# Exponentials of the query-major scores: written to an SBUF buffer in place of their PSUM tile

## What was changed

In the steps from the second batch on, the exponential reads the PSUM tile and writes all its 128x1024 results to `attn_ch`. Before the first tile of a step ScalarE waits until the previous step's projections have been added; before each later one it waits until the exponential before it has counted up `exp_done`, as both write the same buffer. The four steps of the first batch stay as they were.

```diff
@@ -847,9 +847,14 @@
                     if m is not None and t == FC2_HIGH_AT:
                         fc2_high(m)
                     moved_out(t)
-                    dst = place(units, "score", t)
+                    src = place(units, "score", t)
+                    dst = src if m is None else attn_ch
+                    if m is not None and t == 0:
+                        act.wait_ge(proj_added, TT * n)
+                    elif m is not None:
+                        act.wait_ge(exp_done, 2 * TILES * n + t)
                     act.wait_ge(neg_max_ready, TILES * n + t + 1)
-                    nc.scalar.activation(dst[:, :], dst[:, :], ACT.Exp, bias=neg_max[:, t:t + 1],
+                    nc.scalar.activation(dst[:, :], src[:, :], ACT.Exp, bias=neg_max[:, t:t + 1],
                                          accum_out=den[:, t:t + 1]).then_inc(exp_done, 1)
```

## The program it belongs to

```python
mod = silu(c) @ ada_w.T + ada_b            # shifts, scales and gates
h = modulate(layernorm(x), shift_msa, scale_msa)
q, k, v = split_heads(h @ qkv_w.T + qkv_b)
attn = where(mask, q @ k.T * HD ** -0.5, -1e9)
attn = softmax(attn) @ v
x = x + gate_msa * (attn @ proj_w.T + proj_b)
h = modulate(layernorm(x), shift_mlp, scale_mlp)
x = x + gate_mlp * (gelu(h @ fc1_w.T + fc1_b) @ fc2_w.T + fc2_b)
```

## Where the time went without the edit

| | |
|---|---|
| time, median of 3 runs | 2237.89 us (2236.91 to 2243.18) |
| the profiled execution: own time / span | 2240.41 / 2238.5 us |
| TensorE matmul busy | 2112.1 us (94%) |
| ScalarE busy | 1415.2 us (63%) |
| VectorE busy | 1175.9 us (53%) |
| row maxima, L1135, 512 of them | 610.7 us, mean 1219 ns |
| query-major exponentials, L852, 512 | 557.3 us, mean 1089 ns |
| key-major exponentials, L866, 512 | 492.7 us, mean 1022 ns |
| TensorE's score matmuls L1483 waiting for L852, 1011 to 1985 us (weight loads / matmuls) | 43.8 / 14.0 us |

### Its profile

The page is one execution under the profiler, slowest core; times in us unless marked ns, Lnnn a source line. Parts: engine busy times, 40 slices in busy tenths (PEclk is TensorE's granted clock), DMA queues, the critical chain, the costliest instruction groups (busy, mean ns, idle before and its releaser), DMA issues.

```text
span 2238.5 us, 24630 instructions
## 1 busy us (share of the span) xinstructions
PE 2112.1 (94%) x8800; PEld 1255.8 (56%) x8800; DVE 1175.9 (53%) x1670; ACT 1415.2 (63%) x1994; POOL 576.6 (26%) x433
## 2 busy tenths in 40 slices
PE   7899988999999999999999999999999999997998
PEld 5444435365564746556374565736556474655777
DVE  4747638374372736658263464847527262564324
ACT  3688888588384766868557384868828476485111
POOL 1301100170212213433120311156121121344432
PEclk9989999999999999999999999999999999999999
DMA  4803110341303014161320303145030300412111
GB/s 159 245 16 77 40 39 1 117 124 58 71 26 89 24 40 118 39 189 48 94 58 21 73 22 92 67 116 158 21 71 25 89 23 25 132 39 80 38 57 37
DMA packets 56577, 160.02 MB, mean 71 GB/s; under 512 B 8451, under 2 KB 11027, under 8 KB 51619
## 3 DMA queue, kind: packets, MB, share of 16 engines
q1 hardware_dynamic: 56486, 158.82, 24.5%
HBM read 92.64 MB, written 14.70 MB: 48 GB/s over the span
## 4 chain that ended last, share of the span: by engine, by line
PE 75%; DVE 11%; ACT 9%; issue 4%; POOL 1%; DMA 0%; SPq 0%; ACTq 0%; DVEq 0%
PE tail L1278 12%; PE tail L1241 12%; PE tail L1421 11%; PE pair L1497 11%; PE pair L1271 7%; PE pair L1483 7%; DVE neg_max L1135 7%; PE pair L1241 4%; ACT probs L866 3%; PE pair L1301 3%; ACT pair L852 3%; PE tail L1264 2%; DVE attn_acc L1035 1%; POOL h_lo L612 1%; ACT x_next L730 1%
## 5 line engine op out<-in xcount | busy, mean ns | idle before, releaser
L1135 DVE TENSOR_REDUCE neg_max<-pair 128x1 f32<-128x1024 f32 x512 | 610.7, 1219 | 55.0 <-PE pair L1483 42.3
L852 ACT ACTIVATE pair<-pair,neg_max 128x1024 f32<-128x1024 f32 x512 | 557.3, 1089 | 120.4 <-DVE neg_max L1135 110.4
L866 ACT ACTIVATE probs<-pair 128x1024 f32<-128x1024 f32 x512 | 492.7, 1022 | 84.9 <-PE pair L1497 45.8
L1483 PE MATMUL pair<-k_st,q_st 97*128 97x512 f32 x896 | 334.8, 456 | 27.5 <-ACT pair L852 21.5
L1497 PE MATMUL pair<-q_st,k_st 99*128 99x512 f32 x896 | 287.6, 441 | 16.7 <-ACT probs L866 16.1
L1421 PE MATMUL tail<-probs,v_tok 128*32 128x512 f32 x2048 | 276.2, 618 | 2.3 <-ACT probs L866 2.3
L1497 PEld LDWEIGHTS pair<-q_st,k_st 99*128 99x128 f32 x896 | 154.1, 196 | 210.2 <-ACT probs L866 148.2
L597 POOL TENSOR_TENSOR w_lo<-w_raw,w_hi 128x512 fp32r<-128x512 f32 x112 | 140.0, 1282 | 467.1 <-DVE fc_bias L1017 413.6
L1483 PEld LDWEIGHTS pair<-k_st,q_st 97*128 97x128 f32 x896 | 165.8, 192 | 145.3 <-ACT pair L852 81.2
L605 POOL TENSOR_TENSOR u_lo<-u_full,u_hi 128x512 fp32r<-128x512 f32 x128 | 168.0, 1319 | 219.1 <-DVE u_hi L1023 219.1
L1023 DVE CAST u_hi<-u_full 128x512 fp32r<-128x512 f32 x128 | 77.4, 611 | 273.2 <-ACT u_full L747 227.8
(11 more groups left out here) (136 smaller groups left out, 2675.5 us busy)
## 6 DMA issues: line engine op xcount, KB each, us to landing
w_raw<-in_wfc SPq DMA_DIRECT2D x16, 1026.0 KB, 5.1
w_raw<-in_wfc SPq DMA_DIRECT2D x16, 1024.0 KB, 4.9
q_st<-q_hi SPq DMA_DIRECT2D x112, 128.0 KB, 2.4
k_st<-k_hi SPq DMA_DIRECT2D x112, 128.0 KB, 2.4
w_qkv<-in_wqkv SPq DMA_DIRECT2D x17, 769.5 KB, 4.4
x_next<-in_x SPq DMA_DIRECT2D x4, 2048.0 KB, 8.6
attn_acc<-in_x SPq DMA_DIRECT2D x4, 2048.0 KB, 10.1
mlp_acc<-in_fc_b SPq DMA_DIRECT2D x4, 2048.0 KB, 16.5
```

Source lines behind the costliest of these rows:

```text
L852: nc.scalar.activation(dst[:, :], dst[:, :], ACT.Exp, bias=neg_max[:, t:t + 1], accum_out=den[:, t:t + 1]).then_inc(exp_done, 1)
L866: nc.scalar.activation(probs[:, (kt % 2) * HG + h, :], place(units, "key", j)[:, :], ACT.Exp).then_inc(exp_done, 1)
L1135: nc.vector.tensor_reduce(neg_max[:, t:t + 1], place(units, "score", t)[:, :], AX_X, ALU.max, negate=True).then_inc(neg_max_ready, 1)
L1483: last = nc.tensor.matmul(dst[:, half * N:(half + 1) * N], stacks(n)[0][0:MAX_ROW, h, qt * P:(qt + 1) * P], stacks(n)[1][0:MAX_ROW, h, hal ...
```

## Forecast, written ahead of the run

TensorE was taken to set the pace at 1.40 us a tile, ScalarE only at each step's crowded start. Losing 0.4 us and regaining 0.14 gave 12 x 0.26 = 3 us: 2241 us predicted, range 2233 to 2254 us.

## Measured

New time over old: 1.0064, so slower.

The kernel with the change takes 2253.85 us (median of 5 runs, 2252.93 to 2256.63) against 2239.22 us before (5 runs): a ratio of 1.0064, 95% interval 1.0049 to 1.0079. It is slower by 14.6 us. The profiled execution took 2256.63 us, with a span of 2254.8 us.

The account below looks back on a forecast made before the run.

Parts of the forecast that it names:

- The wait on the projection has long been met.: At the first tile of a changed step, the wait for the previous step's projections was already satisfied; no cost entered.
- A new spacing of 1.17 us, 0.08 more than now: Between starts of successive exponentials: 0.95 + 0.19 (accumulator read) + 0.03 (self-wait) = 1.17 us.
- The latency of a lone exponential falls by about 0.07 us: Writing SBUF instead of PSUM shortens one exponential; about 0.14 us a step returns at maxima turn and key-major handover.
- 0.4 us a step lost in the crowded start: At a step's start, five or so exponentials run back to back, each 0.08 us later: 0.4 us lost.
- The 58 us of waits: TensorE's waits for ScalarE at the crowded starts of all such steps, put at some 58 us over them.
- nothing is lost: Where the second MLP product fills TensorE, 1.17 us an exponential still fits into 1.40 us a tile: no loss.
- The strongest way to the other side: Looped computed counts delay the next wait: 1.35 us a tile, 1.3 us a step lost, 2254 us; slower had chance 0.30.

## Looking back

### Why the prediction was right in its range and wrong in its centre

**The measured outcome.** The change costs 14.6 us (ratio 1.0064, interval 1.0049 to 1.0079), and its two added waits cost it, not the destination: with both waits and the exponentials back in place in PSUM the kernel took 2256.1 us, and with SBUF targets by turns in two buffers, without the wait on the projection and with self-waits that did not block, 2242.9 us against 2239.3 before. The cost has two parts. Of the twelve changed steps six run in loops; the six that open or close a batch are written out. ScalarE waiting for its own last exponential (the self-wait) costs 0.3 to 0.67 us in each of twelve steps. The wait on the projection, met long before, costs 1.2 to 1.3 us in each of the six written-out steps. By the lengths of the steps this is some 13.7 us together. The forecast was 2241 us, between 2233 and 2254 us; the measured 2253.85 us lies at the upper edge of that range and 13 us from its centre, and that it lies inside is in part luck, as the slower outcome judged below shows.

**"The wait on the projection has long been met."** True, and the step of the forecast that failed: it was counted as nothing. With two waits ahead of the step's first exponential, the wait for the row maximum became an instruction of its own, and the compiler's table load stood behind it. The load of 1.28 us started 1.67 us after ScalarE had become idle (2.55 us in two of the steps), when the maximum was there, and the exponential 1.29 us after that. With this wait alone added to the old kernel the first eight tiles of a step that opens a batch took 12.97 us in place of 11.67; with this wait alone removed from the changed kernel, 12.05 in place of 13.39. That is 7.4 to 7.9 us in six steps, more than half of the whole. The Trainium skill ("ScalarE: Activation LUTs", section "What ACT_TABLE_LOAD costs") has 1283 ns for the load, as the trace does, and a drain of about 1380 ns on top; here the exponential started 1.29 us after the load's start, so no such drain is seen, and the measurement decides.

**"A new spacing of 1.17 us, 0.08 more than now", from the start of one exponential to the next.** Too small: 1.24 us in the written-out steps and 1.32 us in the looped ones, against 1.09. The order of the pieces was right (the accumulator read must end, then some 0.03 us: it was 0.04). What was mis-sized is the time up to the read: it was taken as 0.95 us after key-major exponentials that write SBUF, follow each other at 0.92 us and are 1.02 us long, and their speed was put down to the SBUF target; but they have no bias and no accumulator. Where 0.92 became 0.95 the forecast does not say. The measured time from an exponential's start to its read is 0.99 to 1.01 us into SBUF as into PSUM, and the exponential itself grew from 1088 to 1115 ns. The Trainium skill ("ScalarE: Activation LUTs", section "What ACT_TABLE_LOAD costs") gives some 93 ns more for each pointer operand such as a bias. The 93 ns between 1115 with a bias and a row sum and 1022 with neither, both from PSUM into SBUF, agree with it, though no run here varied the bias alone. The other 0.08 us in the loops is the computing of the next count behind the blocking wait, which the forecast named as a possibility but put at more.

**"The latency of a lone exponential falls by about 0.07 us"**, so that 0.14 us a step would come back at the turn of the maxima and at the handover to the key-major stretch. Nothing came back; it rests on the same mistake about the target. With SBUF targets and no blocking wait a looped step took the same 129.8 us as before. At the handover the self-waits even cost: the key-major stretch of a looped step took 41.98 us with the change and 41.97 with self-waits in the last twenty-two tiles only, against 41.81 before.

**"0.4 us a step lost in the crowded start", less what comes back 3 us in all.** This is the start of a step, where a table load, the cast of the weights and V's evacuations keep ScalarE busy and TensorE waits for it. The place was right, the size not. The first eight tiles grew by 0.62 us in a looped step, and the rest of its score tiles gave 0.13 us of it back. With self-waits at tiles 1 to 9 only, a looped step lost 0.47 us. The 58 us of waits that the forecast gave for this place add the two queues of TensorE, on which one wait can count twice; they entered no term of the sum.

**In the filled stretch "nothing is lost".** This is the rest of the score tiles, where the second MLP product fills TensorE and a tile takes 1.40 us. Right: with exponentials 1.31 us apart TensorE went on with a tile each 1.40 us, and with self-waits in tiles 10 to 31 only, the kernel took 2243.4 us, 1.1 us over before at the same granted clock, most of it the 0.17 us at the handover in each looped step.

**"The strongest way to the other side", 2254 us.** The forecast named a slower outcome, in which the computing of the counts behind a blocking wait makes it 1.35 us a tile and costs 1.3 us in each of twelve steps. The number was met and half of the reason: the looped steps did take 1.32 us a tile, but they are six of the twelve and lost 0.67 us each; most of the rest, 7.4 to 7.9 us, came from the held table load, which the forecast did not have. A right sum from wrong terms, and so luck.

**The granted clock.** Between single runs of the unchanged kernel it goes with a difference of 22 us (2232.2 us at 0.982, 2254.8 us at 0.966), more than the change makes. The change's own runs had 0.973 to 0.977, close to the median before, so its 14.6 us are nearly all schedule: 13.2 us at equal clock. Taking the wait on the projection out of the changed kernel shortened the steps by some 8 us, yet that kernel took 2257.7 us, as its clock was 0.968. Why it stayed lower in all six of its runs is open.

### What to carry to other kernels

A wait costs by what it holds, not by when it is met: a second wait ahead of an engine's first activation after a change of tables can put the table load behind the first datum (here in the steps that are written out; in the looped ones the load stayed early), so look at where the load stands, and leave out a wait that another one already implies. Giving each activation the same destination buffer ties it to the end of the one before, here some 0.15 to 0.23 us an exponential where ScalarE is the limit and almost nothing where it has slack; a second buffer by turns takes it away. When a change shifts the schedule by tenths of a microsecond per step, compare stretches of the same step and runs at the same granted clock before believing the total.

### What was not expected of the hardware

An activation with a bias and an accumulated sum took 1115 ns into SBUF and 1088 ns into PSUM, both 128x1024 fp32 from PSUM, while the read of the accumulator began 0.99 to 1.01 us after its start with either. The next activation started 0.11 us ahead of the end of that read when it was free to, 0.04 us after it behind a wait with a constant count, and 0.12 us after it behind one with a computed count. An added wait that had long been met moved a table load 1.67 us later, where it made the wait for the datum an instruction of its own. And the mean granted clock of one kernel whose TensorE is 94% busy varied from 0.966 to 0.982 between its runs, at 1.31 us for each 0.001; the traces show falls to 1.2 GHz of 6.8 or 10.2 us behind the handover from one stretch to the next.
